# One-hot matrices of a graph message loop in bfloat16, its fp32 operands as three bfloat16 parts

### What is the reference?

```python
src = concatenate([edge_index[0], loops]); dst = concatenate([edge_index[1], loops])
a_src = (h * att_src).sum(-1); a_dst = (h * att_dst).sum(-1)
e = leaky_relu(a_src[src] + a_dst[dst], negative_slope=0.2)
e_max = segment_max(e, dst, num_segments=M)
ee = exp(e - e_max[dst])
denom = segment_sum(ee, dst, num_segments=M)
alpha = ee / (denom[dst] + 1e-16)
msg = h[src] * alpha[:, :, None]
agg = segment_sum(msg, dst, num_segments=M)
```

### What was edited?

`hot`, `hot_t` and the identity become bfloat16, and the eight transposes go to one bfloat16 PSUM tile, copied by one ACT instruction. The destination terms are split once, ahead of the loop, into three bfloat16 parts side by side; one matmul for each column multiplies all three, and a DVE reduction in every turn adds the three results. The messages are split in every turn by five DVE instructions into three bfloat16 parts, which three matmuls for each column add up in PSUM. The gathers still wait for the `message` step; `out` now waits for the last split. The expert products keep fp32.

```diff
-        hot = m.sbuf(f"{tag}_hot", [P, 2, BATCH, P])
-        hot_t = m.sbuf(f"{tag}_hot_t", [P, 2, BATCH, P])
+        hot = m.sbuf(f"{tag}_hot", [P, 2, BATCH, P], BF16)
+        hot_t = m.sbuf(f"{tag}_hot_t", [P, 2, BATCH, P], BF16)
+        unit = m.sbuf(f"{tag}_unit", [P, P], BF16)
+        at_parts = m.sbuf(f"{tag}_at_parts", [P, TILES, 3, 2 * heads], BF16)
+        at = m.sbuf(f"{tag}_at", [P, BATCH, 2, heads])
...
-        ps_turn = [m.psum(f"{tag}_ps_turn{h}") for h in range(2)]
+        parts = m.sbuf(f"{tag}_parts", [P, 2, BATCH, 3, ROW], BF16)
+        ps_turn = stack.enter_context(nc.psum_tensor(f"{tag}_ps_turn", [P, BATCH * P], BF16))
         ps_dst = m.psum(f"{tag}_ps_dst")
         ps_out = [m.psum(f"{tag}_ps_out{k}") for k in range(2)]
...
-        weigh = Steps(m.sem(f"{tag}_weigh"), ["score", "leaky", "least", "shifted", "message"])
+        weigh = Steps(m.sem(f"{tag}_weigh"), ["at", "score", "leaky", "least", "shifted", "message", "first", "rest", "second", "left", "third"])
...
-                v.wait_ge(packed, 2)
+                for odd, (start, end) in zip(spare, cuts):
+                    even = block_of[0:1, start:end]
+                    v.scalar_tensor_tensor(even, odd[:, 0:end - start], float(NODE_BLOCKS), even, ALU.mult, ALU.add).then_inc(packed, 1)
+                v.tensor_copy(unit[:], s.ident[:]).then_inc(packed, 1)
+                for part in range(3):
+                    v.tensor_copy(at_parts[:, :, part, :], at_dst[:]).then_inc(packed, 1)
+                    v.wait_ge(packed, 5 + 2 * part)
+                    if part < 2:
+                        v.tensor_tensor(at_dst[:], at_dst[:], at_parts[:, :, part, :], ALU.subtract).then_inc(packed, 1)
+                        v.wait_ge(packed, 6 + 2 * part)
...
                 def scores(n, k):
-                    at = ps_dst[:, 0:2 * BATCH * heads].rearrange("p (j a h) -> p j a h", a=2, h=heads)
                     pe_hot.need(v, "dst", n)
+                    weigh.did(v.tensor_reduce(at[:].rearrange("p j a h -> p j (a h)"), ps_dst[:, 0:6 * BATCH * heads].rearrange("p (j t r) -> p j r t", t=3, r=2 * heads), AX, ALU.add), "at")
+                    weigh.need(v, "at", n)
                     v.wait_ge(gathered[k], 16 * BATCH * (n // 2) + 16 * BATCH)
                     weigh.did(v.tensor_tensor(score[:], taken[:, k, :, width:ROW], at[:, :, 0, :], ALU.add), "score")
...
                     per_head = lambda ap: ap[:, k, :, 0:width].rearrange("p j (h e) -> p j h e", h=heads)
                     weigh.did(v.tensor_tensor(per_head(message), per_head(taken),
                                               over(message[:, k, :, width:ROW], P, BATCH, heads, width // heads), ALU.mult), "message")
+                    whole = message[:, k, :, :]
+                    weigh.need(v, "message", n)
+                    weigh.did(v.tensor_copy(parts[:, k, :, 0, :], whole), "first")
+                    weigh.need(v, "first", n)
+                    weigh.did(v.tensor_tensor(whole, whole, parts[:, k, :, 0, :], ALU.subtract), "rest")
+                    weigh.need(v, "rest", n)
+                    weigh.did(v.tensor_copy(parts[:, k, :, 1, :], whole), "second")
+                    weigh.need(v, "second", n)
+                    weigh.did(v.tensor_tensor(whole, whole, parts[:, k, :, 1, :], ALU.subtract), "left")
+                    weigh.need(v, "left", n)
+                    weigh.did(v.tensor_copy(parts[:, k, :, 2, :], whole), "third")
...
                 def hot_turned(n, k):
                     pe_hot.need(a, "turned", n)
-                    for h in range(2):
-                        last = a.activation(hot_t[:, k, h * HALF:(h + 1) * HALF, :].rearrange("p j d -> p (j d)"), ps_turn[h][:], ACT.Copy)
-                    act_hot.did(last, "hot_t")
+                    act_hot.did(a.activation(hot_t[:, k, :, :].rearrange("p j d -> p (j d)"), ps_turn[:], ACT.Copy), "hot_t")
...
                 def turned(n, k):
                     marks.need(p, "hot", n)
                     act_hot.need(p, "hot_t", n - 1)
                     for j in range(BATCH):
-                        last = p.transpose(ps_turn[j // HALF][:, (j % HALF) * P:(j % HALF + 1) * P], hot[:, k, j, :], s.ident[:])
+                        last = p.transpose(ps_turn[:, j * P:(j + 1) * P], hot[:, k, j, :], unit[:])
                     pe_hot.did(last, "turned")
 
                 def at_destinations(n, k):
                     act_hot.need(p, "hot_t", n)
-                    weigh.need(p, "shifted", n - 1)
+                    weigh.need(p, "at", n - 1)
                     for j in range(BATCH):
                         if j % 2 == 0:
                             blocks = two_blocks(p, n, j)
                         b = blocks[j % 2]
-                        last = p.matmul(ps_dst[:, 2 * heads * j:2 * heads * (j + 1)], hot_t[:, k, j, :],
-                                        at_dst[:, bass.ds(b, 1), :].rearrange("p b r -> p (b r)"), start=True, stop=True)
+                        last = p.matmul(ps_dst[:, 6 * heads * j:6 * heads * (j + 1)], hot_t[:, k, j, :],
+                                        at_parts[:, bass.ds(b, 1), :, :].rearrange("p b t r -> p (b t r)"), start=True, stop=True)
                     pe_hot.did(last, "dst")
 
                 def out(n, k):
-                    weigh.need(p, "message", n)
+                    weigh.need(p, "third", n)
                     adds.need(p, f"sum{BATCH - 1}", n - 2)
                     for j in range(BATCH):
-                        last = p.matmul(ps_out[k][:, j * ROW:(j + 1) * ROW], hot[:, k, j, :], message[:, k, j, :], start=True, stop=True)
+                        for part in range(3):
+                            last = p.matmul(ps_out[k][:, j * ROW:(j + 1) * ROW], hot[:, k, j, :], parts[:, k, j, part, :], start=(part == 0), stop=(part == 2))
                     pe_out.did(last, "out")
```

More of the change, by code:

```diff
@@ L2326, in gather_messages @@
     PAIRS = SORTED // BATCH // 2
-    HALF = BATCH // 2
     WORDS = SORTED // 2
@@ L2335, in gather_messages @@
         source = m.sbuf(f"{tag}_source", [P, 2, BATCH], I32)
-        hot = m.sbuf(f"{tag}_hot", [P, 2, BATCH, P])
-        hot_t = m.sbuf(f"{tag}_hot_t", [P, 2, BATCH, P])
-        lane_id = hot_t[:, 0, 0, :].bitcast(I32)
+        hot = m.sbuf(f"{tag}_hot", [P, 2, BATCH, P], BF16)
[3 more added lines that the diff above has]
+        at = m.sbuf(f"{tag}_at", [P, BATCH, 2, heads])
         taken = m.sbuf(f"{tag}_taken", [P, 2, BATCH, ROW])
@@ L2342, in gather_messages @@
         message = m.sbuf(f"{tag}_message", [P, 2, BATCH, ROW])
-        ps_turn = [m.psum(f"{tag}_ps_turn{h}") for h in range(2)]
+        parts = m.sbuf(f"{tag}_parts", [P, 2, BATCH, 3, ROW], BF16)
+        lane_id = message[:, 0, :, :].rearrange("p j r -> p (j r)")[:, 0:P].bitcast(I32)
+        ps_turn = stack.enter_context(nc.psum_tensor(f"{tag}_ps_turn", [P, BATCH * P], BF16))
         ps_dst = m.psum(f"{tag}_ps_dst")
@@ L2370, in gather_messages @@
         pe_out = Steps(m.sem(f"{tag}_pe_out"), ["out"])
-        odd_a, odd_b = hot[:].rearrange("p k j d -> p (k j d)")[0:1, :].bitcast(I32), taken[:].rearrange("p k j r -> p (k j r)")[0:1, :].bitcast(I32)
-        CUT = 2 * BATCH * P
+        spare = [hot[:].rearrange("p k j d -> p (k j d)")[0:1, :].bitcast(I32), hot_t[:].rearrange("p k j d -> p (k j d)")[0:1, :].bitcast(I32),
+                 taken[:].rearrange("p k j r -> p (k j r)")[0:1, :].bitcast(I32)]
+        CUT = BATCH * P
+        cuts = [(0, CUT), (CUT, 2 * CUT), (2 * CUT, WORDS)]
         pairs = s.block_map[:, 0:SORTED].rearrange("a (w h) -> a w h", h=2)
         load_all(nc, [(from_node[:], s.edge_source), (local[:], s.edge_local), (block_of[:, 0:WORDS], pairs[:, :, 0]),
-                      (odd_a[:, 0:CUT], pairs[:, 0:CUT, 1]), (odd_b[:, 0:WORDS - CUT], pairs[:, CUT:WORDS, 1]),
-                      (block_of[:, WORDS:WORDS + 1], s.block_map[:, SORTED:SORTED + 1])] + ahead.loads, loaded)
+                      (block_of[:, WORDS:WORDS + 1], s.block_map[:, SORTED:SORTED + 1])]
+                 + [(odd[:, 0:end - start], pairs[:, start:end, 1]) for odd, (start, end) in zip(spare, cuts)] + ahead.loads, loaded)
         with nc.Block() as block:
@@ L2396, in _ @@
                 v.tensor_copy(lanes, lane_id)
-                for even, odd in ((block_of[0:1, 0:CUT], odd_a[:, 0:CUT]), (block_of[0:1, CUT:WORDS], odd_b[:, 0:WORDS - CUT])):
-                    v.scalar_tensor_tensor(even, odd, float(NODE_BLOCKS), even, ALU.mult, ALU.add).then_inc(packed, 1)
-                v.wait_ge(packed, 2)
+                for odd, (start, end) in zip(spare, cuts):
[8 more added lines that the diff above has]
+                        v.wait_ge(packed, 6 + 2 * part)
                 def sources(n, k):
@@ L2467, in _ @@
             def _(p):
-                p.wait_ge(packed, 2)
+                p.wait_ge(packed, 9)
                 def turned(n, k):
```

### What did one profiled run look like?

One profiled execution on the slowest core, in us unless ns is written; L12 is line 12 of the kernel. 1 busy time (PEld: TensorE's weight loads), 2 busy tenths in 40 slices (PEclk: granted clock), 3 DMA queues, 4 the chain that ended last, 5 costly groups with the idle time before them and its releaser, 6 DMA issues. The chain is left out here.

```text
span 18785.6 us, 256110 instructions
## 1 busy us (share of the span) xinstructions
PE 13500.6 (72%) x67950; PEld 10480.0 (56%) x67951; DVE 11234.7 (60%) x25167; ACT 6883.3 (37%) x11444; POOL 8671.0 (46%) x9153
## 2 busy tenths in 40 slices
PE   0176258034478868888886288888888988888997
PEld 0164123012145558888886266666666666666765
DVE  8932223352477753333332667877878877788786
ACT  0010112032133222322322125555555555555554
POOL 0000220502200016666665047777777777777775
PEclk9555579556789866666665599999999999999998
DMA  0041211121100021111111365555555555555554
GB/s 27 0 65 23 64 50 50 36 50 37 44 10 12 11 18 17 17 17 17 18 17 11 109 141 80 81 81 80 82 81 81 80 81 81 81 81 81 82 81 81
DMA packets 1425402, 1013.26 MB, mean 54 GB/s; under 512 B 754994, under 2 KB 1269342, under 8 KB 1423068
## 3 DMA queue, kind: packets, MB, share of 16 engines
q0 software_dynamic: 291360, 475.56, 17.9%
q1 hardware_dynamic: 1132668, 519.83, 14.6%
q10 hardware_dynamic: 576, 8.39, 0.1%
HBM read 803.24 MB, written 200.31 MB: 53 GB/s over the span
## 5 line engine op out<-in xcount | busy, mean ns | idle before, releaser
L2935 PE MATMUL l3c_ps_set<-l3c_table,x_turned 128*128 (+1 forms) x24576 | 6254.6, 413 | 292.2 <-ACT x_turned L2902 219.2
L2935 PEld LDWEIGHTS l3c_ps_set<-l3c_table,x_turned 128*128 128x128 f32 x24576 | 4704.8, 194 | 1714.6 <-issue 342.2
L2968 POOL DMA_INDIRECT l3c_taps<-l3c_quads,l3c_entry_at x3456 | 3275.2, 948 | 1053.2 <-issue 1014.8
L2968 POOL DMA_INDIRECT x_turned<-l3c_quads,l3c_entry_at x2688 | 2541.1, 945 | 832.2 <-issue 791.1
L2388 POOL DMA_INDIRECT l2m_taken<-l2f_table,l2m_source x2192 | 2068.3, 944 | 1241.5 <-issue 662.5
L3058 DVE TENSOR_TENSOR x_turned<-l3c_ps_set,x_turned 128x288 f32<-128x288 f32 x3072 | 1385.2, 454 | 840.7 <-PE l3c_ps_set L2935 740.4
L2902 ACT ACTIVATE x_turned<-x_turned 128x1536 f32<-128x1536 f32 x1024 | 1521.2, 1486 | 32.5
L2899 ACT ACTIVATE x_turned<-x_turned,l3c_slab_row 128x384 f32<-128x384 f32 x2048 | 1087.9, 605 | 714.8 <-DMA x_turned<-l3c_heights 641.5
L2899 ACT ACTIVATE x_turned<-l3c_spread,l3c_slab_row 128x384 f32<-128x384 f32 x2048 | 1094.2, 605 | 600.3 <-PE l3c_ps_set L2935 507.6
L2443 DVE TENSOR_TENSOR l2f_sums<-l2f_sums,l2m_ps_out 128x20 f32 x2184 | 382.0, 175 | 1094.7 <-DVE l2f_sums L2443 895.6
L2484 PE MATMUL l2m_ps_dst<-l2f_at_dst,l2m_hot_t 128*128 x4400 | 987.2, 357 | 29.4 <-issue 19.0
(11 more groups left out here) (647 smaller groups left out, 20415.7 us busy)
## 6 DMA issues: line engine op xcount, KB each, us to landing
x_turned<-l3c_heights SPq DMA_DIRECT2D x512, 192.0 KB
l3c_spread<-l3c_heights SPq DMA_DIRECT2D x512, 192.0 KB
l3c_taps<-l3c_quads,l3c_entry_at POOLq DMA_INDIRECT x3456
l3c_quads<-l3p_corners SPq DMA_DIRECT2D x256, 192.0 KB, 3.5
x_turned<-l3c_quads,l3c_entry_at POOLq DMA_INDIRECT x2688
l2m_taken<-l2f_table,l2m_source POOLq DMA_INDIRECT x2192, 2.6
s_mix<-in_L_conv_weights SPq DMA_DIRECT2D x64, 512.0 KB, 9.9
l2f_store<-l2x_done SPq DMA_DIRECT2D x128, 256.0 KB, 2.5
```

What stands on the lines that cost most here:

```text
L2935: last = p.matmul(ps_set[number % BANKS][:, 0:WIDE], hats[:, m % 2, j, i * P:(i + 1) * P], values, start=(j == 0), stop=(j == SLABS - 1))
L2968: q.indirect_dma_start(taps[g][:, j - gathered[g].start, :], None, quads, bass.IndirectOffsetOnAxis(ap=entry_at[:, k, j:j + 1], axis=0)).t ...
```

### How long did it take before?

| what | before |
|---|---|
| median time | 18802.21 us |
| time of the profiled execution | 18787.35 us |
| its span | 18785.6 us |
| PE busy, whole span | 13500.6 us (72%) |
| DVE busy, whole span | 11234.7 us (60%) |
| gathers of the loop (L2388) | 2192, first start 6912.7 us, last start 10217.3 us |
| granted TensorE clock between 8000 and 9000 us | 0.64 of full speed |
| in these 1000 us | PE 864.13, DVE 333.86, ACT 301.05, POOL 616.29 us busy |

### What was predicted before the run?

The bound was taken to be a loop between DVE and PE. Plus 4.0, minus 1.3 is 2.7 us a pair, 370 us in 137 pairs, less 50 us for the clock: 19120 us, range 18720 to 19350 us.

### What happened to the run time?

Slower: a run takes 1.8% more time than it did.

| | before | after |
|---|---|---|
| median time | 18802.59 us (18795.13 to 18815.37, 4 runs) | 19141.22 us (19131.49 to 19159.12, 4 runs) |
| ratio | | 1.018, 95% interval 1.0163 to 1.0198 |
| span of the profiled execution | 18785.6 us | 19141.9 us |
| first to last start of a gather | 6912.7 to 10217.3, 3304.6 us | 6922.0 to 10543.0, 3621.0 us |
| PE busy, 8000 to 9000 us | 864.13 us | 459.06 us |

The kernel is slower by 1.8%. TensorE's busy time in the loop is nearly halved, and the loop is 316 us longer. The span grew by 356 us: besides the loop's own growth, it starts 9 us later (five other kernels with the same work ahead of it start 0 to 5 us later, so most of the 9 us is not shown to be the change's), the part between it and the last stage is 9 us longer, and the last stage, whose code is unchanged, took 7685 us from its first to its last product where it took 7664 us before.

What follows compares the result with a forecast made beforehand.

Steps and rivals of the forecast that it cites:

- Where the loop is bound: Message loop: DVE works through both turns, then waits 5.6 us for PE's down product; the gathers do not bound it.
- The added work: DVE's splits and reduction with waits, some 1.6 us and 0.4 us a turn, paid in both turns: about 4.0 us a pair.
- the transposes off the path: PE's transposes in the message loop: they get shorter off the path, with no gain counted.
- The products of the messages: PE's out step: 24 single-pass products replace 16 passes of 0.215 us, taking 2.7 us, 0.7 us less.
- The destination products: PE's destinations, 3.6 us before: passes halve, but PE reads four block numbers for them; only 0.6 us gained.
- The clock: Granted clock: better in places, for which 50 us were taken off the added time.
- The other side: PE's reads hide under matmuls, destinations 3.6 to 1.0 us, clock rises: pair 1 to 2 us shorter, about 18600 us; faster 0.17.

### Why was the prediction right, and which steps were not?

- **The outcome.** Slower was forecast, by 318 us; the kernel became 339 us slower. The main cause is DVE's added work on the path. Without the five split instructions, with every product left in place, the kernel took 18712.75 us, about 405 us less than the changed kernel on the same chip and 0.35% less than the kernel before; without the reduction it took 165 us less. TensorE's side could have paid for that work, but its reads of block numbers kept most of the gain away: with constant addresses in their place and all of DVE's added work left in, the changed kernel took 474 us less, which is 0.7% below the kernel before.
- **Where the loop is bound.** The forecast said that DVE runs through both turns of a pair and then waits for TensorE's last products, with the gathers off the path. That holds: the gathers still waited for DVE 261.5 us in 1000, and a DVE instruction of 0.35 us cost 0.56 us, with its wait, in each of the two turns.
- **The added work, 4.0 us a pair, was sized right in sum.** The five splits with their waits were put at 1.6 us a turn, the reduction at 0.4 us. The chain of five takes 1.8 us. In the first turn 1.6 us of it showed, since 0.2 us fell into an idle stretch that DVE had ahead of its sums anyway. In the second turn 1.4 us showed, since TensorE had not been free at once before either: eight fp32 transposes ran on past the message step's end and put off the first product by some 0.3 us. The forecast had the transposes off the path; in the kernel before they were on it by this much. The reduction cost 0.56 us a turn, its wait of 0.19 us being the part left out. Together that is about 4.2 us a pair, and 3.95 us by the two stretches in which the work lies.
- **The products of the messages were mis-sized.** They were put at half the time a pass, 2.7 us for 24 products, a gain of 0.7 us. They took 0.81 us, 34 ns each, against 3.44 us for 16 fp32 passes; the start of what follows moved up by 2.05 us. The Trainium skill, page TensorE: Matmul & The Clock Gate, section "Weight-path perf modes — Fast Weight Load (FWL) and DoubleRow", says that weights of 128 columns in a type other than fp32 are loaded by a faster path; the trace fits it, 24 weight loads in 0.72 us where 16 in fp32 took 3.53 us, but no run here tells this path from the halved passes.
- **The destination products gave nothing.** A gain of 0.6 us was counted. From their first to the first down product it was 3.41 us before and is 3.77 us after, a loss of 0.36 us. The forecast named the cause, TensorE's reads of block numbers, and was still too generous. Replacing the reads by constant addresses took 474 us from the changed kernel and nothing from the kernel before (0.9997, interval 0.9987 to 1.0006).
- **The clock.** 50 us, 0.36 us a pair, were taken off for a better clock; the granted clock between 8000 and 9000 us fell from 0.64 to 0.61 instead. The down products, whose code is unchanged, took 3.88 us in place of 3.78 us up to the bias step, 0.1 us a pair; that the clock is the reason is not shown. Without the splits the granted clock was 0.57, in a kernel that was faster than before.
- **How the errors met.** A pair became 2.36 us longer, and 2.3 us were forecast. Of this the added work is right within 0.1 us. On TensorE's side the forecast counted 0.7 us for the products of the messages where 2.05 us came, 0.6 us for the destinations where 0.36 us were lost, and 0.36 us for the clock where 0.1 us was lost: 1.66 us in sum against 1.59 us. So the way and the bound were foreseen, and the closeness of 19120 to 19141 us is luck, as three wrong terms cancelled. Some 40 of the 356 us of span lie outside the loop and were in no term.
- **The other side.** The forecast's way to a faster kernel needed the reads to hide under the matmuls. They did not. TensorE's side without any added DVE work did gain, 160 us (one run), and that gain was capped by the same reads, which there follow a wait for ScalarE's copy of the transposed matrices.

### What carries over to other kernels?

Splitting an operand to keep exactness in a narrow type pays TensorE with the splitting engine's time: before doing so, find which engine's stream is unbroken in the timeline, and count each new instruction there with its wait, on both sides of a pipelined pair. Halving the passes of matmuls whose addresses are read inside the loop gained only down to the time of the reads. The trace shows these as idle time put down to "issue" once they surface, and hides them before; running both versions with constant addresses separates the two. And average over all rounds of a loop before adding up its terms: in the one pair traced the tail came out 0.45 us shorter after the change, in the mean 0.15 us.

### What did the runs show of the hardware?

Bfloat16 products of 128 by 128 weights with 20 columns are quick beside fp32 ones: 24 took 0.81 us and 8 alone 0.38 us, where 16 fp32 passes, also eight products, took 3.44 us. The eight transposes of a second turn took 1.04 us in bfloat16 and 1.97 us in fp32, those of a first turn 0.61 and 1.09 us. With a read of block numbers ahead of it, a group of two bfloat16 destination products came every 1.1 us, 0.36 us of work and 0.72 to 0.76 us of idle time.

The third split (L2454) takes 0.49 us in most turns, although the first two casts of the same size take 0.24 us. Timeline of the kernel after, two such casts with the gather started last before each:

```profile
8024.89 0.94 POOL L2393 DMA_INDIRECT l2m_taken<-l2f_table,l2m_source  x1 [6.77 <-DVE l2m_message L2448]
...
8025.41 0.49 DVE L2454 CAST l2m_parts<-l2m_message 128x160 bf16<-128x160 f32 x1
...
8035.67 0.97 POOL L2393 DMA_INDIRECT l2m_taken<-l2f_table,l2m_source  x1 [0.30 <-DVE l2m_parts L2450]
8035.85 0.24 DVE L2454 CAST l2m_parts<-l2m_message 128x160 bf16<-128x160 f32 x1
```

Of the 15 casts of this line between 8000 and 8200 us, the 14 that started 0.51 to 0.53 us after a gather's start took 0.48 to 0.49 us, and the one that started 0.18 us after took 0.24 us. In the kernel without the reduction, 8 of 16 started within 0.40 us, or 0.91 us, of a gather's start, and all 8 took 0.24 us; of the other 8, which started at 0.51 to 0.53 us, six took 0.49 to 0.50 us. The gathers themselves kept their 945 ns on average. The Trainium skill, page SBUF — State Buffer, section "A bandwidth-pool intuition that's wrong (but worth ruling out)", speaks of a port lock between VectorE and GpSimd; a lock of this kind fits the pattern, but the trace shows it only at one phase of the gather, and no run here took the gathers away, so the cause stays open. It is about 0.24 us a turn, at most 66 us in 274 turns, and part of the 405 us that the five splits cost.
